# A three-layer attention kernel: three attention cores with their layer work between them, against one stream of 24 head groups with beats of layer work inside

**Profiler page.** One profiled execution on the slowest core, in us unless ns is written; L12 is line 12 of the kernel. 1 busy time (PEld: TensorE's weight loads), 2 busy tenths in 40 slices (PEclk: granted clock), 3 DMA queues, 4 the chain that ended last, 5 costly groups with the idle time before them and its releaser, 6 DMA issues.

```text
span 1031.0 us, 16676 instructions
## 1 busy us (share of the span) xinstructions
PE 870.2 (84%) x6413; PEld 460.4 (45%) x6413; DVE 697.6 (68%) x1272; ACT 520.8 (51%) x1017; POOL 239.2 (23%) x332
## 2 busy tenths in 40 slices
PE   1797888887357799999999899486789999999988
PEld 0486455554233333434444467363233444333456
DVE  7973565654886687877776446838768777777353
ACT  1431355554032367677776654122257776676742
POOL 9500354555331011111111100022001111111120
PEclk9967799999676799999999999777689999999999
DMA  6330322210014221111110000005031111110001
GB/s 174 108 66 1 111 67 71 71 48 1 0 54 121 67 62 43 29 48 32 41 47 1 1 1 1 1 1 156 18 106 36 36 48 47 48 47 2 2 0 42
DMA packets 54591, 47.91 MB, mean 46 GB/s; under 512 B 13640, under 2 KB 48112, under 8 KB 54384
## 3 DMA queue, kind: packets, MB, share of 16 engines
q1 hardware_dynamic: 52640, 46.30, 17.0%
q10 hardware_dynamic: 1872, 0.55, 0.3%
HBM read 32.80 MB, written 13.63 MB: 45 GB/s over the span
## 4 chain that ended last, share of the span: by engine, by line
PE 61%; DVE 21%; ACT 6%; POOL 4%; issue 4%; DMA 2%; SPq 1%; ACTq 0%; DVEq 0%
PE pv_bank L452 14%; PE score_bank L434 13%; PE max_bank L407 13%; DVE neg_max L1040 7%; ACT probs L761 5%; PE max_bank L411 4%; PE max_bank L632 3%; PE score_bank L640 2%; PE max_bank L488 2%; POOL probs L1420 2%; DVE stats L966 1%; POOL probs L1416 1%; SPq L1333 1%; DVE qk_split L1017 1%; DVE normed L990 1%
## 5 line engine op out<-in xcount | busy, mean ns | idle before, releaser
L1040 DVE TENSOR_REDUCE neg_max<-max_bank 128x4 f32<-128x1024 f32 (+7 forms) x416 | 422.0, 1044 | 171.3 <-PE max_bank L411 170.0
L761 ACT ACTIVATE probs<-score_bank 128x512 f32<-128x512 f32 (+2 forms) x784 | 391.3, 555 | 258.0 <-PE score_bank L434 250.0
L407 PE MATMUL max_bank<-k_rows,q_rows 96*128 96x256 bf16 (+3 forms) x1024 | 267.5, 329 | 14.5 <-DVE neg_max L1040 6.3
L434 PE MATMUL score_bank<-q_rows,k_rows 98*128 98x512 bf16 (+3 forms) x1056 | 248.8, 316 | 27.3 <-DMA q_rows<-neg_max_rows 20.5
L452 PE MATMUL pv_bank<-probs,v_all 128*9 128x512 f32 (+3 forms) x2112 | 202.4, 456 | 22.6 <-POOL probs L1420 18.6
L1406 POOL TENSOR_SCALAR_AFFINE_SELECT probs<-probs 128x512 f32<-128x512 f32 x128 | 81.6, 637 | 459.7 <-ACT probs L761 459.5
L434 PEld LDWEIGHTS score_bank<-q_rows,k_rows 98*128 98x128 bf16 x1056 | 89.0, 99 | 186.7 <-ACT probs L761 105.4
L407 PEld LDWEIGHTS max_bank<-k_rows,q_rows 96*128 96x128 bf16 x1024 | 96.9, 101 | 98.9 <-DVE neg_max L1040 38.4
L411 PE MATMUL max_bank<-causal_n,ident_b 128*128 128x128 bf16 x512 | 110.7, 230 | 0.0
L411 PEld LDWEIGHTS max_bank<-causal_n,ident_b 128*128 128x128 bf16 x512 | 52.5, 103 | 39.0 <-issue 6.8
L452 PEld LDWEIGHTS pv_bank<-probs,v_all 128*9 128x9 f32 x2112 | 32.2, 88 | 83.3 <-issue 21.9
(11 more groups left out here) (256 smaller groups left out, 823.9 us busy)
## 6 DMA issues: line engine op xcount, KB each, us to landing
q_rows<-qk_parts SPq DMA_DIRECT2D x144, 96.0 KB
k_rows<-qk_parts SPq DMA_DIRECT2D x144, 96.0 KB
qk_parts<-qk_split SPq DMA_DIRECT2D x48, 256.0 KB, 3.6
q_rows<-neg_max_rows SPq DMA_DIRECT2D x192, 2.0 KB
b_qkv_w<-L_attn_b_w_qkv SPq DMA_DIRECT2D x1, 1536.0 KB, 10.2
x<-L_attn_a_x SPq DMA_DIRECT2D x2, 512.0 KB, 5.8
out<-x SPq DMA_DIRECT2D x4, 256.0 KB, 2.3
b_out_w<-L_attn_b_w_out SPq DMA_DIRECT2D x1, 512.0 KB, 11.3
```

The lines of the kernel that those rows point to most:

```text
L407: mm = nc.tensor.matmul(bank[:, at + k:at + k + w], QA[par][0:MROW, qb // HQ, j, qb % HQ * P:(qb % HQ + 1) * P], KA[par][0:MROW, j, k0 + k ...
L434: mm = nc.tensor.matmul(bank[:, at:at + nq], KA[par][:, j, kb * P:(kb + 1) * P], QA[par][:, c, j, q0 - c * CH:q0 - c * CH + nq], start=u = ...
L761: nc.scalar.activation(PR[:, half + heads[0]:half + heads[0] + nh, 0:nq], st[n % ST_RING][:, 0:nh * nq].rearrange("p (h q) -> p h q", h=nh ...
L1040: v.tensor_reduce(nmax[:, heads[0]:heads[0] + nh, qb], src[:, :, 0:nk], AX.X, ALU.max, negate=True).then_inc(s.mfree, 1)
```

**Timings so far.**

| What | Before |
|---|---|
| Time, median of 3 runs (range) | 1027.96 us (1025.33 to 1036.61) |
| The profiled execution, its own time | 1032.68 us |
| Its span, first to last instruction | 1031.0 us |
| TensorE matmul busy | 870.2 us (84%) |
| VectorE busy | 697.6 us (68%) |
| ScalarE busy | 520.8 us (51%) |
| GpSimd busy | 239.2 us (23%) |
| Mean granted TensorE clock, share of full | 0.909 |
| Chain of work that ended last | TensorE 61%, VectorE 21%, ScalarE 6% |

**Computes.**

```
x: (2, 1024, 128)
# 1. on u = layernorm(x): local attention, 16 heads of 8, window 128, plus 64 pooled latents per batch, mixed by a gate
local  = softmax(q k^T / sqrt(8), the 128 tokens before) v
remote = softmax(rq rk^T / sqrt(8), pooled latents of earlier chunks) rv @ rout_w + rout_b
gate   = sigmoid(local @ gl_w + remote @ gr_w)
x      = x + (gate * local + (1 - gate) * remote) @ out_w + out_b
# 2. (and 4.) causal attention and a feed-forward part
z      = layernorm(x)
z      = z + attention(rmsnorm(z) * n1_w)                # 16 heads of 8, causal, 1024 tokens
h      = rmsnorm(z) * n2_w
w      = sum of the two largest gates softmax(h @ gate_w.T), normalised
x      = x + z + (silu(h @ up_w.T) @ down_w.T) * w        # hidden width 512
# 3. channel attention, 16 heads of 64: the softmax runs over pairs of channels
x      = x + channel_attention(l2norm(layernorm(x)) * sqrt(128) * gamma)
```

**Modification.** The three cores become one stream of 24 groups. A table, made when the program is built, puts into the stream the max tiles, the loads and "beats" of layer work: while the groups of one batch run, the layer work of the other batch is done between their tiles, spread evenly over a window of the stream (windows: start and end in groups). Batch 1 of the last layer alone is a tail behind the stream. The beats take their banks in turn with the max tiles from the same pair of 1024-column banks (four pairs in the tail), so a beat's evacuation is one instruction of 1024 columns where it was two of 512. The gated activation (Silu) is one ScalarE instruction of 1024 columns per bank and goes to another buffer; Silu and Exp need different table sets of ScalarE, and its beats stand between exponentials. The inverse square roots of the norms inside the stream, before a ScalarE Sqrt and a VectorE reciprocal, are a chain of VectorE instructions on 128x8 values with three Newton steps. Stores of query and key parts are divided into halves of a batch.

```diff
+LAG = 0.11
+HEADS = [("heads", j) for j in range(4)]
+AFTER_A = HEADS + [("own", 0), ("add", 0), ("sum", 0), ("diff", 0), ("gate", 0), ("mix", 0), ("turn_o", 0), ("pause", 0),
+                   ("out", 0)]
+QKV = [("stats", 0), ("stats", 1), ("root", 0), ("root", 1), ("norm", 0), ("norm", 1), ("turn", 0), ("pause", 0),
+       ("qk", 0), ("split", 0), ("v", 0), ("split", 1), ("store", 0), ("qk", 1), ("split", 2), ("split", 3), ("store", 1)]
+AFTER_F = HEADS + [("turn_o", 0), ("pause", 0), ("proj", 0), ("zstats", 0), ("zstats", 1), ("zroot", 0), ("znorm", 0),
+                   ("znorm", 1), ("turn_2", 0), ("pause", 0), ("gates", 0), ("up", 0), ("top", 0), ("up", 1), 
+                   ("up", 2), ("weights", 0), ("up", 3), ("weights", 1)
+                   ] + [("down", i) for i in range(2 * TPC)]
+CHANNEL = [("bstats", 0), ("bstats", 1), ("broot", 0), ("broot", 1), ("bnorm", 0), ("bnorm", 1), ("b_gram", 0),
+           ("b_turn", 0), ("b_t", 0), ("b_t", 1), ("b_prod", 0), ("b_prod", 1), ("b_nq", 0), ("b_nk", 0), ("b_scales", 0),
+           ("b_sim", 0), ("b_simq", 0), ("b_max", 0), ("b_shift", 0), ("pause", 0), ("b_sum", 0), ("b_attn", 0),
+           ("b_av", 0), ("pause", 0), ("b_m", 0), ("pause", 0), ("b_out", 0)]
...
+    def __init__(self, plans, windows, tail):
+        self.plans = plans
+        self.groups = len(plans)
+        self.tile0 = [sum(p.nt for p in plans[:g]) for g in range(self.groups + 1)]
+        self.step0 = [sum(p.ns for p in plans[:g]) for g in range(self.groups + 1)]
+        points = [(g, k, m, g + (sum(p.cols[:k]) + p.cols[k] * m / len(p.tiles[k])) / sum(p.cols))
+                  for g, p in enumerate(plans) for k in range(p.ns) for m in range(len(p.tiles[k]))]
+        c_a = sum(plans[0].cols[:plans[0].chunk - 1]) / sum(plans[0].cols)
+        items = []
+        for g, p in enumerate(plans):
+            first = p.alone if g == 0 else 0
+            t0 = 0.0 if g == 0 else c_a if g == 1 else g - 1 + LAG
+            t1 = c_a - 1e-6 if g == 0 else g + LAG
+            done, total = 0, sum(p.weight[first:])
+            for e in range(first, p.nm):
+                items.append((t0 + (t1 - t0) * done / total, ("max", g, e)))
+                done += p.weight[e]
+        for t0, t1, beats in windows:
+            for n, beat in enumerate(beats):
+                together = beat[4] % TPC if beat[3] == "down" else 0
+                items.append((t0 + (t1 - t0) * (n - together + 0.5) / len(beats) + 1e-9 * together, beat))
+        for g in range(self.groups):
+            p = plans[g]
+            if g > 1:
+                items.append((g - 2 + sum(p.cols[:p.k_half + 1]) / sum(p.cols) + 0.05, ("load", g, 0)))
+                items.append((g - 1 + 0.01, ("load", g, 1)))
+        items.sort(key=lambda i: i[0])
+        self.at, self.pre, self.tail = {}, [("max", 0, e) for e in range(plans[0].alone)], tail
+        here = 0
+        for t, entry in items:
+            if entry[0] == "side" and entry[3] == "down" and entry[4] % TPC:
+                here += 1
+            while here + 1 < len(points) and points[here + 1][3] <= t:
+                here += 1
+            self.at.setdefault(points[here][:3], []).append(entry)
...
+        self.bank, self.prev, last = [], [], {}
+        for n in range(len(self.owner)):
+            bank = n % 2 if n < self.first_tail else (n - self.first_tail) % 4
+            self.bank.append(bank)
+            self.prev.append(last.get(bank))
+            last[bank] = n
...
-        TB = [UT[:, b * 2 * BW:(b + 1) * 2 * BW] for b in range(B)]
-        PB = [UT[:, (2 + b) * 2 * BW:(3 + b) * 2 * BW] for b in range(B)]
+        TB = [UT[:, 2 * b * 2 * BW:(2 * b + 1) * 2 * BW] for b in range(B)]
+        PB = [UT[:, (2 * b + 1) * 2 * BW:(2 * b + 2) * 2 * BW] for b in range(B)]
+        def hidden(b, i):
+            at = b * GROUPS // B * S + i * 2 * CH
+            return UT[:, at:at + 2 * CH]
...
+        windows = [(HALF + 0.12, GROUPS - 1.25, side("a", 0, AFTER_A) + side("q0", 0, QKV)),
+                   (GROUPS + 0.12, GROUPS + HALF - 1.1, side("a", 1, AFTER_A) + side("q0", 1, QKV)),
+                   (GROUPS + HALF + 0.12, 2 * GROUPS - 1.1,
+                    side("f0", 0, AFTER_F) + side("b", 0, CHANNEL) + side("q1", 0, QKV)),
+                   (2 * GROUPS + 0.12, 2 * GROUPS + HALF - 1.1,
+                    side("f0", 1, AFTER_F) + side("b", 1, CHANNEL) + side("q1", 1, QKV)),
+                   (2 * GROUPS + HALF + 0.12, 3 * GROUPS - 0.3, side("f1", 0, AFTER_F))]
+        table = Table([PLAN_A] * GROUPS + [PLAN_F] * 2 * GROUPS, windows, side("f1", 1, AFTER_F))
...
+        def claim(pe, entry):
+            n = table.slot[entry]
+            if table.bank[n] > 1 and table.prev[n] is None:
+                wait_exp(pe, table.tile0[ALL] - 1)
+                wait_evac(pe, 2 * ALL - 1)
+            elif table.prev[n] is not None:
+                owner = table.owner[table.prev[n]]
+                if owner[0] == "max":
+                    wait_max_read(pe, owner[1], owner[2])
+                else:
+                    wait_side_read(pe, owner)
+            return pairs[table.bank[n]]
...
+            for g in range(ALL):
+                for k in range(table.plans[g].ns):
+                    to = table.next(g, k)
+                    for m in range(table.rounds(g, k)):
+                        for entry in table.entries(g, k, m):
+                            if entry[0] == "max":
+                                pe_max(pe, entry[1], entry[2])
+                            elif entry[0] == "side":
+                                pe_side(pe, *entry[1:])
+                        if m == ST_RING:
+                            pe_values(pe, g, k)
+                        if m < table.tiles_next(g, k):
+                            pe_score(pe, to[0], to[1], m)
+                    if table.rounds(g, k) <= ST_RING:
+                        pe_values(pe, g, k)
+            for entry in table.tail:
+                pe_side(pe, *entry[1:])
...
-            def hidden(c):
-                if c >= 2:
-                    act.wait_ge(s_dfull, toD.at[f_ + " down"][c - 2])
-                for f in range(FB):
-                    bank = toA.take(act)
-                    nc.scalar.activation(PR[:, c % 2 * G + f, :], bank, ACT.Silu).then_inc(s_aempty, 1)
...
+            elif name == "up":
+                bank = side_bank(act, me)
+                nc.scalar.activation(hidden(b, i), bank[:, :], ACT.Silu).then_inc(s_sact, 1)
+            elif name == "weights" and i == 0:
+                act.wait_ge(s_gd[n], b + 1)
+                nc.scalar.activation(SR[:, tiles_of(b), :], SR[:, tiles_of(b), :], ACT.Exp).then_inc(s_gx[n], 1)
...
+            def inverse_root(dst, of):
+                y, t, vv = root_y[:, :], root_t[:, :], root_v[:, :]
+                link(v.tensor_copy(vv, of))
+                link(v.tensor_scalar(t.bitcast(I32), vv.bitcast(I32), 1, None, ALU.logical_shift_right))
+                link(v.tensor_scalar(y.bitcast(I32), t.bitcast(I32), -1.0, float(0x5F3759DF), ALU.mult, ALU.add))
+                for n in range(3):
+                    link(v.scalar_tensor_tensor(out=t, in0=y, scalar=-0.5, in1=y, op0=ALU.mult, op1=ALU.mult))
+                    link(v.tensor_tensor(t, t, vv, ALU.mult))
+                    last = v.scalar_tensor_tensor(out=dst if n == 2 else y, in0=t, scalar=1.5, in1=y, op0=ALU.add, op1=ALU.mult)
+                    if n < 2:
+                        link(last)
+                return last
...
+                elif name == "zroot":
+                    link(v.tensor_tensor(ms[:, at], mv[:, at, 0], mv[:, at, 0], ALU.mult))
+                    link(v.tensor_tensor(ms[:, at], ms[:, at], mv[:, at, 1], ALU.add))
+                    link(v.tensor_scalar(ms[:, at], ms[:, at], 1e-6, None, ALU.add))
+                    link(inverse_root(r2[:, at], ms[:, at]))
...
+                elif name == "down" and i % TPC == TPC - 1:
+                    first = key(stage, b, "down", i // TPC * TPC)
+                    dve.wait_ge(s_xz[n], b + 1)
+                    bank = side_bank(dve, first)
+                    for u in range(TPC):
+                        t = b * TPB + i // TPC * TPC + u
+                        last = v.scalar_tensor_tensor(out=X[:, t, :], in0=bank[:, u * P:(u + 1) * P], scalar=cw[:, t:t + 1],
+                                                      in1=X[:, t, :], op0=ALU.mult, op1=ALU.add)
+                    last.then_inc(s_sdve, 1)
+                    wait_side_read(dve, first)
+                elif name == "bstats":
...
+        def sp_load(sp, g, half):
+            s, b, par = core(g), g % GROUPS // HALF, g % 2
+            sp.wait_ge(s.stored[half], (KBLK + PARTS) * 16 * (b + 1))
+            if g > 1:
+                old = g - 2
+                plan = table.plans[old]
+                wait_scores(sp, table.tile0[old] + (plan.nt if half else plan.nt_half) - 1)
```

(136 more changed lines are left out.)

1123 lines of the change are left out of this document (542 added, 581 removed).

**Forecast.** TensorE was taken to bound the causal cores, with no engine full between them. Idle time and low clock there, 111 us, less 35 given back left 76, rounded up to 85 us: 943 us, range 898 to 992.

**Effect.**

| | Before | After |
|---|---|---|
| Time, median | 1029.2 us (4 runs) | 1091.39 us (4 runs, 1080.46 to 1094.75) |
| Span of the profiled execution | 1031.0 us | 1091.4 us |
| TensorE busy / idle | 870.2 / 160.8 us | 878.9 / 212.5 us |
| VectorE busy | 697.6 us | 722.3 us |
| ScalarE busy | 520.8 us | 536.6 us |

What follows compares the result with a forecast made beforehand.

Steps and rivals of the forecast that it cites:

- The idle time between the cores: Between the cores, idle time can go: 46 us from 240 to 380 us and 31 us from 600 to 720 us.
- 10 us per window: In each of two windows of layer work, TensorE and VectorE wait for each other over two banks: 10 us given back.
- The low clock between the cores: Between the cores, the low clock costs at most some 34 us, recovered if beats in the stream run at full clock.
- The 40 us per batch of the forecast: In the feed-forward, channel attention and next queries window, TensorE needs about 82 + 40 us, the groups taking 2.9 of 30.
- The root chains on VectorE: Root chains on VectorE in the stream give back some 5 us.
- The tail: The tail, already 87% busy with both batches, has one batch left in it and is given nothing net.
- The table loads of the Silu beats: About 24 table loads of 1283 ns, 31 us on ScalarE, a third of it felt: 10 us given back.
- The way to a slower kernel: Every beat waiting for another engine stops the in-order stream, some 200 at 0.7 us; 1050 us with full table loads; slower 0.07.
- the whole gain of 85: Whole kernel: 111 - 35 leaves 76, rounded up to 85 us since the order of beats relieves some waits for loads.

**Why the prediction was wrong.**

It was forecast that the kernel would become 8% faster, 943 us, because layer work of one batch would fill TensorE's idle time in the head groups of the other. It became 5.8% slower, 1091.4 us. The main cause of the measured outcome: layer work that VectorE must do now stands, in program order, in front of the row maxima that free the two banks TensorE fills next, so that TensorE stands still. With only the Newton steps of 16 inverse roots left out (128 VectorE instructions of about 0.2 us) the kernel took 1057.2 us, 34 us less. A second cause is that the last feed-forward part of batch 0 went from the tail into the stream: with it back in the tail the kernel took 1072.6 us, 19 us less. Against this stands little gain, as the two batches, which used to hide each other's chains between the cores, no longer run side by side: one batch's feed-forward, channel attention and query work takes some 120 us by itself and about 101 us spread through the head groups, but the kernel before did both batches of it, together, in 157 us. This last reason is read from stretches of the traces; no kernel with the new beats and both batches side by side between the causal cores was run.

Step by step:

- The idle time between the cores was to go, 46 us around the local layer and 31 us between the two causal cores. This is the step that failed. Around the local layer (groups 4 to 11) TensorE's idle time fell by only 8 us, from 54.9 to 47.0; in groups 12 to 19, with the feed-forward, channel attention and next queries, it rose from 48.5 to 85.8 us, and over the span from 160.8 to 212.5 us. In the first long window, four head groups with one batch's layer work, it is idle for 43 us, 32 of them waiting for VectorE, where the forecast had set 10 us per window for such waits; four such groups before had 2 us of idle time. Idle time of one engine was counted as room, though the work to be put there is a chain across three engines and needs the same VectorE order and the same two banks as the head groups.
- The low clock between the cores was to give back 34 us. In sum nothing of it came: TensorE's busy time went from 870.2 to 878.9 us (8.5 us less around the local layer, 17 us more behind it) and the mean granted clock from 0.909 to 0.908. In the long windows the clock is 0.90. Less the 117.5 us of four groups before, TensorE is busy for 62 and 59 us with one batch's layer work; whatever the lower clock adds to the head groups is in these figures too. For the work between the two causal cores before, the trace has this row (start:end, length, then busy us of TensorE, of its weight loads, of VectorE, ScalarE and GpSimd, each with its instructions, then the granted clock, the DMA share and GB/s):

```profile
567.26:755.62 188.36, 143.59 (x890) 90.99 (x889) 113.58 (x332) 69.54 (x127) 22.64 (x26) 0.82 0.12 31
```

  It holds one head group of some 30 us of TensorE; the other 113 us, about 57 for each batch, ran at a clock of 0.82 with it included. The 40 us per batch of the forecast were read from 600 to 720 us alone and left out the layer work on both sides of it. Even a window without any idle time would so last about 178 us, 20 less than a batch's share before (119.6 + 78.6); by this estimate the most to be had from the two long windows was about 40 us.
- The root chains on VectorE were priced at 5 us. Leaving out two thirds of their instructions gave 34, seven times that. They had been counted as a little more work for VectorE; what was not in view is that a chain of up to 30 dependent instructions is one unbroken stop, 6.0 us, for an engine whose partner has two banks in hand. With the chains cut into four pieces each the kernel took 1077.4 us, 14 us less, though not clear of noise; in its trace 26 us of TensorE's idle time behind group 4 are gone, where leaving the steps out took away 28.
- The tail was given nothing net, a term without a price for what moved into the stream. Measured, the last four groups are 33 us longer and the tail, with one batch in place of two, 1 us shorter. With batch 0's last feed-forward part put back beside batch 1's the kernel took 1072.6 us, 19 us less: in its trace the last four groups are 36 us shorter and the tail 21 us longer than in the changed kernel (70.6 against 49.5 us). So the batch costs 36 us in the stream and 21 us in the tail. The changed kernel's tail with one batch is poorly filled (TensorE busy 32 of 49.5 us, clock 0.74). Why it is as long as the old one with both (50.2 us) is in part open: with both, the new tail and the last four groups still take 17 us more than they took before.
- The table loads of the Silu beats were priced at 31 us on ScalarE, a third of it felt, 10 us. With Exp in its place 27 loads and 34.6 us of ScalarE went, and 10 us of the time. That agrees in size, but the 10 us are not clear of noise (1.0483 [1.0437, 1.0529] against 1.0577 [1.0480, 1.0674]).
- The way to a slower kernel was named: every beat that waits for another engine stops the in-order stream, 1050 us, given as the unlikely case (0.07). What happened is of that kind, in fewer and longer stops: 29 waits, 43 us in all, in the first long window. Its price does not follow from its own terms. 200 beats at 0.7 us are 140 us, more than the whole gain of 85; with the table loads in full that sums to some 1104 us, nearer to the 1091.4 measured than either figure that was stated.

With the Newton steps left out, Exp in place of Silu and the last feed-forward part of batch 0 back in the tail, all at once, the kernel took 1037.1 us against 1025.7 before. So these three make up about 51 of the 60 us. What is left of the stream wins 32 us around the local layer and loses 20 us in the long windows and 9 us behind them, so that it brings nothing that can be seen in the timed runs. TensorE is still idle for some 32 us in each long window, 24 of them in the first waiting for VectorE; whether more than two banks would take that away was not tried.

The Trainium skill ("Perfetto Trace Analysis", section "Optimization Strategy") says that interleaving regimes with different busiest engines may improve a kernel. Here the regimes were not that different: in causal head groups VectorE is busy for 79% of the time (93.98 of 119.71 us), and the layer work put among them needs it for 51 to 53 us per batch (147.01 and 144.72 less 94), nearly as much as TensorE's 59 to 62; no run here shows a case with regimes farther apart.

**What to carry to other kernels.**

Before work is laid into another stretch, ask what it will stand in front of on each in-order engine it uses, and how many buffers the partner has to get past the longest piece: a chain of dependent small instructions counts by its unbroken length and not only by its busy time. Ask also what hid that work's latency where it stood. Two batches of one chain side by side filled each other's waits better (157 us for two, where one alone takes some 120 us, 12 of them root chains that the old form lacked) than head groups with two banks did. And before work is moved out of a tail, compare what it costs at both places: here one batch's part cost 36 us in the stream and 21 us beside its twin in the tail.

**What the runs showed that was not expected.**

- The granted clock follows the gaps: in four pure head groups it is 1.00, with beats among them 0.90, in a block of one batch's layer work 0.71, and without the Newton steps the mean over the span rose from 0.908 to 0.925.
- The low clock cost TensorE little in the layer work. With each batch's beats in one block, at a clock of 0.71, its busy time from group 4 to group 20 was 587 us, against 579 us with the beats spread, where the clock in the long windows was 0.90: 4 us per batch.
- A VectorE instruction on 128x8 values takes 0.17 us and the next dependent one starts 0.2 us after its start, so the 12 instructions of one root take 2.4 us; a ScalarE square root on the same shape took 0.3 us before, with a table load of 1.28 us where it changed the set.
